# Value cells moved into their own pair of heads, and memory retrieval in 512 columns begun inside attention

### Which function is being tuned?

```python
q, k, v = x @ w_q.T, x @ w_k.T, x @ w_v.T
sigma = elu(q) + 1
a_mem = einsum('bsd,mde->mbse', sigma, memories)
raw   = einsum('bsd,md->mbs', sigma, memory_norms)
w     = softmax(raw.mean(-1), axis=0)                       # over the 4 memories
mem_out = einsum('mbse,mb->bse', a_mem / clip(raw)[..., None], w)
local   = causal_attention(q, k, v)                         # 16 heads
y = layernorm(x + (g * mem_out + (1 - g) * local) @ w_o.T)  # g = sigmoid(gate)
h = relu(bitlinear(y, w_up)) ** 2                           # ternary weights, 8 bit activations
out = layernorm(y + bitlinear(h, w_down))
```

### What was edited?

Value cells of a pair are made beside the first eight steps of the same pair, key cells of the next pair beside the last eight. Pair 0 no longer has its values ahead of attention, and pair 7 has value cells beside steps 112 to 119. Beside steps 123 to 129 the eight cells of the first memory's first 512 columns are made. Retrieval then goes memory by memory in blocks of 512 columns, from a ring of four buffers, with VectorE alone summing the four memories in place. 30 ternary pieces instead of 40 are made in attention, none from step 112 on; the other 34 follow in retrieval. The split of the magnitude sums shifts toward the query stage, the wait for the norms moves from the start of TensorE's program to their first use, and the output projection of the first rows begins with 12 of 16 chunks ahead of the last transposes.

```diff
-MAG_Q, MAG_KV = 32, 20
+MAG_Q, MAG_KV = 48, 14
-SUM_STEP, THR_STEP, PIECE_STEP = 41, 43, 46
+SUM_STEP, THR_STEP, PIECE_STEP, LAST_PAIR = 45, 47, 50, 112
+FIRST_MEM = {123: [0], 124: [1], 125: [2], 126: [3], 127: [4], 128: [5], 129: [6, 7]}
+def beside(step):
+    p, t = divmod(step, 16)
+    if step >= NSTEP or (t >= 8 and p == NPAIR - 1):
+        return [("m", 0, ss) for ss in FIRST_MEM.get(step, [])]
+    return [("v", p, t), ("v", p, 8 + t)] if t < 8 else [("k", p + 1, t - 8)]
-NA, NP = 40, 64
+NA, NP = 30, 64
...
-        membuf = [tile("membuf0", 128, M4 * NCK * 256, BF16, 0),
-                  tile("membuf1", 128, M4 * NCK * 256, BF16, 32768)]
+        ring = (0, 16384, 32768, 188416)
+        memt = [tile("mem%d" % i, 128, NCK * CH, BF16, at) for i, at in enumerate(ring)]
+        acc = [tile("acc0", 128, 8 * CH, F32, 49152), tile("acc1", 128, 8 * CH, F32, 81920)]
+        wstA = [tile("wstA0", 128, 2048, F32, 188416), tile("wstA1", 128, 2048, F32, 196608)]
+        wstM = [tile("wstM0", 128, 2048, F32, 163840), tile("wstM1", 128, 2048, F32, 73728)]
...
-            return NA + max(0, min(NP - NA, (NP - NA) * (n - 2) // 50))
+            return NA + max(0, min(NP - NA, (NP - NA) * (i - 4) // 96))
...
+            g.wait_ge(th_v, NA)
+            memory(0)
...
+            g.wait_ge(ac_mm, CELL["k", 7, 7] + 1)
+            sigma(range(0, 4))
+            g.wait_ge(s_mm, LAST_PAIR)
+            sigma(range(8, 12))
+            g.wait_ge(ac_mm, CELL["o", 55, 0] + 1)
+            sigma(range(12, 16))
             g.wait_ge(ac_mm, CELL["v", 7, 15] + 1)
+            sigma(range(4, 8))
+            for k in range(1, 16):
+                if k == 3:
+                    g.wait_ge(ac_mm, CELL["m", 0, 7] + 1)
+                elif k >= 5:
+                    g.wait_ge(m_mm, 8 * (k - 4))
+                memory(k)
             for ht in range(4):
-                g.wait_ge(m_mm, 56 if ht < 2 else 64)
+                g.wait_ge(m_mm, (8 * 12, 8 * 13, 8 * 14, 8 * 14)[ht])
...
+                if i + 2 == NA:
+                    sy.wait_ge(n_v, NSTEP)
+                    sy.wait_ge(ac_mm, len(CELL))
...
-            t.wait_ge(mn_in, 16)
             def raw(n):
                 oc, lc = QUNITS[n]
+                t.wait_ge(mn_in, 16)
...
+            def retrieve(k, ss, dst):
+                for dc in range(NCK):
+                    mm = t.matmul(dst[:, 0:CH], sigT[:, dc * OWN + ss * 128: dc * OWN + (ss + 1) * 128],
+                                  memt[mem_slot(k)][:, dc * CH:(dc + 1) * CH],
+                                  start=(dc == 0), stop=(dc == NCK - 1))
+                return mm
...
+                    else:
+                        t.wait_ge(sig_in, 256)
+                        t.wait_ge(mem_in[mem_slot(0)], mem_full(0))
+                        retrieve(0, n, free_cell(("m", 0, n))).then_inc(ac_mm, 1)
...
+            for i in range(120):
+                k, ss = divmod(i + 8, 8)
+                if ss == 0:
+                    t.wait_ge(mem_in[mem_slot(k)], mem_full(k))
+                if i >= 6:
+                    t.wait_ge(m_ev, i - 5)
+                retrieve(k, ss, ps[i % 6]).then_inc(m_mm, 1)
+                if k >= 4 and k % 4 == 0 and ss % 2:
+                    turned(k - 4 + ss // 2)
...
+            for ht in range(3):
+                t.wait_ge(m_ev, 117 + ht)
+                t.wait_ge(wo_in[ht], 64)
+                projected(0, ht, range(12))
+                if ht < 2:
+                    turned(12 + 2 * ht)
+                    turned(13 + 2 * ht)
...
-                for _ in range(min(2, 128 - mags)):
+                for _ in range(min(2 if step % 8 < 4 else 1, 128 - mags)):
...
+                if m == 0:
+                    v.tensor_scalar(sums, ps[i % 6][:, 0:CH], coef, None, ALU.mult).then_inc(m_ev, 1)
+                elif m < 3:
+                    v.scalar_tensor_tensor(sums, ps[i % 6][:, 0:CH], coef, sums, ALU.mult, ALU.add).then_inc(m_ev, 1)
+                else:
+                    if et:
+                        v.wait_ge(t_mm, 4 * et)
+                    v.scalar_tensor_tensor(mtok[:, ss * CH:(ss + 1) * CH], ps[i % 6][:, 0:CH], coef, sums,
+                                           ALU.mult, ALU.add).then_inc(m_ev, 1)
```

More of the change, by code:

```diff
@@ L42 @@
 NSTEP = 16 * NPAIR
-MAG_Q, MAG_KV = 32, 20
-SUM_STEP, THR_STEP, PIECE_STEP = 41, 43, 46
+MAG_Q, MAG_KV = 48, 14
[6 more added lines that the diff above has]
+    return [("v", p, t), ("v", p, 8 + t)] if t < 8 else [("k", p + 1, t - 8)]
 def cell_order():
-    cells = [("k", 0, n) for n in range(8)] + [("v", 0, n) for n in range(16)]
+    cells = [("k", 0, n) for n in range(8)]
     for step in range(NSTEP + 2):
-        p, t = divmod(step, 16)
-        if p < NPAIR - 1:
-            cells += [("k", p + 1, t)] if t < 8 else [("v", p + 1, 2 * t - 16), ("v", p + 1, 2 * t - 15)]
+        cells += beside(step)
         if step % 2 and step >= 3:
@@ L76, in build_program @@
     woB = dt("woB", [4 * 128, NCK * CH], F32, kind="ExternalInput")
-    memB = dt("memB", [32 * 128, NCK * 256], F32, kind="ExternalInput")
+    memB = dt("memB", [16 * 128, NCK * CH], F32, kind="ExternalInput")
     mnB = dt("mnB", [128, NCK * M4], F32, kind="ExternalInput")
@@ L141, in build_program @@
         sigT = tile("sigT", 128, NCK * OWN, BF16, 131072)
-        scrB1 = tile("scrB1", 128, 1024, F32, 163840)
-        scrB2 = tile("scrB2", 128, 1024, F32, 172032)
-        membuf = [tile("membuf0", 128, M4 * NCK * 256, BF16, 0),
-                  tile("membuf1", 128, M4 * NCK * 256, BF16, 32768)]
-        mtok = [tile("mtok0", 128, 8 * 256, BF16, 65536), tile("mtok1", 128, 8 * 256, BF16, 69632)]
-        wst = [tile("wst0", 128, 2048, F32, 188416), tile("wst1", 128, 2048, F32, 196608)]
+        ring = (0, 16384, 32768, 188416)
+        memt = [tile("mem%d" % i, 128, NCK * CH, BF16, at) for i, at in enumerate(ring)]
+        acc = [tile("acc0", 128, 8 * CH, F32, 49152), tile("acc1", 128, 8 * CH, F32, 81920)]
+        mtok = tile("mtok", 128, 8 * CH, BF16, 65536)
+        wstA = [tile("wstA0", 128, 2048, F32, 188416), tile("wstA1", 128, 2048, F32, 196608)]
+        wstM = [tile("wstM0", 128, 2048, F32, 163840), tile("wstM1", 128, 2048, F32, 73728)]
         tnb = tile("tnb", 128, 2048, BF16, 176128)
@@ L205, in build_program @@
         sw_in = [sem("sw_in%d" % i) for i in range(4)]
-        mem_in = [sem("mem_in0"), sem("mem_in1")]
+        mem_in = [sem("mem_in%d" % i) for i in range(4)]
         q_mm, q_cp, q_ev, q_relu, q_exp, raw_mm, raw_v = (
@@ L219, in build_program @@
         rawt_mm, coef_v = sem("rawt_mm"), sem("coef_v")
-        m_mm, m_s, m_v = (sem(n) for n in ("m_mm", "m_s", "m_v"))
+        m_mm, m_ev = sem("m_mm"), sem("m_ev")
         swred_v, swsc_v = sem("swred_v"), sem("swsc_v")
@@ L256, in piece, with pieces_m, mem_slot, mem_full @@
             return wdn8, wdnB, u, c * 2048
-        def pieces_m(n):
-            return NA + max(0, min(NP - NA, (NP - NA) * (n - 2) // 50))
+        def pieces_m(i):
+            return NA + max(0, min(NP - NA, (NP - NA) * (i - 4) // 96))
+        def mem_slot(k):
+            return k % 4 if k else 3
+        def mem_full(k):
+            return 16 * 4 * len([i for i in range(k + 1) if mem_slot(i) == mem_slot(k)])
         areas, last_in, before = [], {0: -1, 1: -1}, []
@@ L322, in pool_program, with memory @@
                 g.dma_start(vw[:], wvB.ap()[p * 128:(p + 1) * 128, :]).then_inc(v_in, 16)
-            g.wait_ge(ac_mm, CELL["v", 7, 15] + 1)
[L325 to L340, removed]
+            def memory(k):
+                for dq in range(4):
+                    g.dma_start(memt[mem_slot(k)][:, dq * 2048:(dq + 1) * 2048],
+                                memB.ap()[k * 128:(k + 1) * 128, dq * 2048:(dq + 1) * 2048]
+                                ).then_inc(mem_in[mem_slot(k)], 16)
@@ new lines, in sigma @@
+            def sigma(dcs):
+                for dc in dcs:
+                    g.dma_start(sigT[:, dc * OWN:(dc + 1) * OWN], sigd.ap()[dc * 128:(dc + 1) * 128, :]
+                                ).then_inc(sig_in, 16)
+            g.wait_ge(th_v, NA)
+            memory(0)
+            for i in range(3):
+                g.wait_ge(sig_st[i], 16 * len(range(i, 32, 3)))
+            g.wait_ge(ac_mm, CELL["k", 7, 7] + 1)
+            sigma(range(0, 4))
+            g.wait_ge(s_mm, LAST_PAIR)
+            sigma(range(8, 12))
@@ L342, in pool_program @@
+            g.wait_ge(ac_mm, CELL["o", 55, 0] + 1)
+            sigma(range(12, 16))
+            g.wait_ge(ac_mm, CELL["v", 7, 15] + 1)
+            sigma(range(4, 8))
[5 more added lines that the diff above has]
+                memory(k)
             for ht in range(4):
-                g.wait_ge(m_mm, 56 if ht < 2 else 64)
+                g.wait_ge(m_mm, (8 * 12, 8 * 13, 8 * 14, 8 * 14)[ht])
+                if ht == 3:
+                    g.wait_ge(m_ev, 24)
@@ L347, in pool_program @@
                                 ).then_inc(wo_in[ht], 16)
```

(139 more changed lines are left out.)

### Where does the old version spend its time?

The page is one execution under the profiler, slowest core; times in us unless marked ns, Lnnn a source line. Parts: engine busy times, 40 slices in busy tenths (PEclk is TensorE's granted clock), DMA queues, the critical chain, the costliest instruction groups (busy, mean ns, idle before and its releaser), DMA issues.

```text
span 2104.2 us, 35582 instructions; the slowest of 8 cores (2086.5 to 2104.2 us)
## 1 busy us (share of the span) xinstructions
PE 1953.9 (93%) x13786; PEld 1266.2 (60%) x13786; DVE 1008.3 (48%) x1483; ACT 676.1 (32%) x1087; POOL 80.5 (4%) x154
## 2 busy tenths in 40 slices
PE   3999998999999999953699999999799999999998
PEld 1444455767767768642588888888444444444443
DVE  1335537878476777754434544442266433232222
ACT  1333323655666666543311111111033323221000
POOL 3000000000000000020000000001100000000000
PEclk9999999999999999986799999999899999999999
DMA  9927558788246545479236677765653202032200
GB/s 156 182 63 213 151 131 266 206 223 240 78 126 183 149 146 142 150 156 252 83 74 159 164 172 167 169 140 121 129 189 123 81 1 81 21 140 80 81 40 40
DMA packets 63952, 287.66 MB, mean 137 GB/s; under 512 B 7723, under 2 KB 11948, under 8 KB 43692
## 3 DMA queue, kind: packets, MB, share of 16 engines
q0 software_dynamic: 20576, 121.66, 27.8%
q1 hardware_dynamic: 43212, 163.73, 23.9%
HBM read 323.13 MB, written 37.75 MB: 172 GB/s over the span
## 4 chain that ended last, share of the span: by engine, by line
PE 79%; DMA 11%; DVE 4%; issue 3%; ACT 2%; POOL 0%; DVEq 0%; SPq 0%; ACTq 0%; POOLq 0%
PE ps_all L617 21%; PE ps_all L460 11%; PE ps_all L695 11%; PE ps_all L678 10%; PE ps_all L489 8%; PE ps_all L479 8%; PE ps_all L531 3%; PE ps_all L546 3%; DMA wst<-wdnB 3%; PE ps_all L561 2%; DMA swst<-wdnB 2%; DMA swst<-wupB 2%; DMA yb<-x_own 2%; DMA mntb<-mnB 1%; DMA wos<-woB 1%
## 5 line engine op out<-in xcount | busy, mean ns | idle before, releaser
L617 PE MATMUL ps_all<-membuf,sigT 128*128 128x256 bf16 x4096 | 449.6, 273 | 0.0
L617 PEld LDWEIGHTS ps_all<-membuf,sigT 128*128 128x128 bf16 x4096 | 400.2, 98 | 46.0
L460 PE MATMUL ps_all<-xTb,wq 128*128 128x512 bf16 x1024 | 229.2, 382 | 32.6 <-DMA mntb<-mnB 32.6
L935 DVE TENSOR_REDUCE nmax<-ps_all 128x1 f32<-128x256 f32 (+7 forms) x128 | 173.6, 1356 | 142.1 <-PE ps_all L534 141.2
L479 PE MATMUL ps_all<-xTb,kw 128*128 128x512 bf16 x1024 | 233.4, 382 | 0.0
L489 PE MATMUL ps_all<-vw,xTb 128*128 128x256 bf16 x2048 | 232.9, 273 | 0.0
L678 PE MATMUL ps_all<-wup,xqT 128*128 128x512 fp8e4 x1024 | 227.3, 380 | 0.0
L695 PE MATMUL ps_all<-wdn,rqT 128*128 128x512 fp8e4 x1024 | 221.5, 379 | 0.0
L489 PEld LDWEIGHTS ps_all<-vw,xTb 128*128 128x128 bf16 x2048 | 198.0, 98 | 22.3
L770 ACT ACTIVATE pp<-ps_all,nmax 128x256 bf16<-128x256 f32 (+7 forms) x128 | 156.3, 1221 | 153.0 <-DVE nmax L935 152.4
L460 PEld LDWEIGHTS ps_all<-xTb,wq 128*128 128x128 bf16 x1024 | 98.0, 98 | 154.8 <-issue 43.2
(11 more groups left out here) (130 smaller groups left out, 1486.1 us busy)
## 6 DMA issues: line engine op xcount, KB each, us to landing
swst<-wupB SPq DMA_DIRECT2D x64, 512.0 KB, 4.9
swst<-wdnB SPq DMA_DIRECT2D x64, 512.0 KB, 4.9
wst<-wupB SPq DMA_DIRECT2D x32, 1024.0 KB, 6.7
wst<-wdnB SPq DMA_DIRECT2D x32, 1024.0 KB, 11.8
membuf<-memB POOLq DMA_DIRECT2D x32, 1024.0 KB, 25.7
wq<-wqB POOLq DMA_DIRECT2D x16, 512.0 KB, 50.1
xTb<-xB POOLq DMA_DIRECT2D x16, 512.0 KB, 56.8
kw<-wkB POOLq DMA_DIRECT2D x8, 1024.0 KB, 11.1
```

The source lines that it names most:

```text
L460: mm = t.matmul(ps[n % 4][:, 0:CH], wq[oc][:, dc * 128:(dc + 1) * 128], xTb[:, lc * 8192 + dc * CH: lc * 8192 + (dc + 1) * CH], start=(dc ...
L617: mm = t.matmul(ps[grp + m // 2][:, (m % 2) * 256:(m % 2) * 256 + 256], sigT[:, dc * OWN + ss * 128: dc * OWN + (ss + 1) * 128], membuf[bu ...
L935: v.tensor_reduce(nmax[:, c:c + 1], scores(step), AX.XY, ALU.max, negate=True).then_inc(mx_v, 1)
```

### How fast was the old version?

| | |
|---|---|
| Time, median of 3 runs | 2105.81 us (lowest 2105.02) |
| Profiled execution, its own time | 2105.7 us |
| Its span (slowest core; cores 2086.5 to 2104.2) | 2104.2 us |
| TensorE busy | 1953.9 us (93%) |
| VectorE busy | 1008.3 us (48%) |
| ScalarE busy | 676.1 us (32%) |
| Moved by DMA | 287.66 MB, mean 137 GB/s |

### What was expected?

TensorE was taken to bound the kernel nearly everywhere, except in the last pair of heads. The terms 70.5 + 14 + 14.6 + 4 - 8 - 10 gave about 85 us off: 2020 us, between 1998 and 2050.

### What happened to the run time?

Run time went down by 4.7%.

The changed kernel is faster: the ratio of its time to that of the kernel before is 0.9529 (95% interval 0.9499 to 0.9558). It took 2002.35 and 2008.83 us; in two further runs (2144.08 and 2153.24 us), as in some of the other kernels', the cores of one die were granted a lower clock, and such runs, and the cores of such a die, are left out of every time, ratio and trace that follows. The profiled execution took 2002.35 us; its slowest core is core 5, as before, with a span of 2000.8 us.

A forecast was written before the change was run, and what follows sets the result against it.

The forecast's parts named there:

- Waits and clock of the last pair: Last pair of heads: 70.5 us of waits for divided weights mostly filled, some 14 us from full clock, about 10 us given back.
- The bare steps and the late sigma load: End of attention: steps 120 to 122, left without filler cells, and the late load of sigma cost about 10 us.
- the 31.6 us of late fetches: Last pair: inside TensorE's 70.5 us, VectorE waits 31.6 us for ternary weight fetches, because memory and sigma loads fill the DMA engines.
- The strongest way to be slower: Retrieval runs short of DMA beside 34 ternary pieces: 10 us late on 15 blocks adds 150 us, about 2170; slower had 0.03.
- 512 columns: Retrieval: a 512-wide matmul costs 224 ns against 2 x 110 ns, so 1,920 of them cost 8 us more.
- Output projection: Around the output projection: waits of 9.6 and 2 us go, plus about 3 us of clock; 14.6 us in the sum.
- Start: Kernel start: TensorE no longer waits for the norms, but the next x chunk holds it; 4 us of 32.6 gained.

### Why was the prediction right, and where its terms were off?

The prediction said: TensorE is the limit except in the last pair, where it waits 70.5 us for divided weights; value and retrieval cells put there, and no ternary pieces, fill these waits; 85 us would come off. About 100 us came off, in the range and on the side forecast. **The main cause is the one named.** TensorE's waits for divided weights in the last pair fell from 70.5 to 5.3 us, and its clock in this stretch rose from 0.68 to 0.95. What each part does in the last pair was measured with kernels that have only some of them; the terms for the columns, the output projection and the start are read from the two traces, no run changed them alone.

- **Waits and clock of the last pair (70.5 + 14 - 10 us predicted).** Measured: 65.2 us of waits gone. The attention matmuls there kept TensorE busy for 46 us before; after, 88.6 less 29 of values and 28 of retrieval is about 31, so by this estimate some 15 us came from the clock. Together about 80 us instead of 74.5. The bare steps and the late sigma load, put at 10 us, cost 5.3 us of waits, all in the three bare steps; TensorE never waited for the load of sigma.
- **What the 70.5 us were.** The prediction told of the chain of scores, maximum, exponential and division and of the 31.6 us of late fetches inside it, without saying which part of the change removes which. With the pieces alone taken out of the last pair of the old kernel, 39.8 us stayed and the time fell to 0.9865 of the old kernel's. With the values alone moved there, 37.1 us stayed (0.9848). With both, 20.4 us stayed (0.9824). The retrieval cells beside the last steps take the rest: moved behind the scores in the changed kernel, they leave 20.3 us of waits and cost some 18 us of time. So the pieces and the values take away 31 and 33 us alone and 50 us together, an overlap of 14, and the retrieval cells the last 15.
- **The strongest way to be slower (retrieval running short of DMA beside 34 pieces) did not come about in the changed kernel, but it was a real one.** In the old retrieval, with 33 pieces and both pieces and values changed in attention, VectorE waited 45.5 us for late fetches on one core and the matmuls of retrieval took 15 us longer: attention ended 50 us earlier there, the whole only 40. In the new retrieval the DMA engines were 0.83 busy, 0.65 before, but TensorE waited 0.7 us, and not for VectorE. That six PSUM banks let VectorE fall further behind is not the reason: with three the kernel took 2005.1 us, the same. What is, the smaller loads or the wider spacing, stays open.
- **512 columns (8 us dearer predicted): the term with the wrong sign, and the largest error.** The price of 224 ns was taken from the query matmuls, of which the first 48 took 13.0 us where 48 later ones take 10.9, and which alternate with other matmuls. In retrieval itself, first after, then before (start us, us, line, count), 416 matmuls of 512 columns take 89.78 us to the next instruction, 215.8 ns each, and 704 of 256 columns 76.85 us, 109.2 ns each:

```profile
990.99 89.95 PE L553 MATMUL ps_all<-mem,sigT 128*128 128x512 bf16 x416 [0.73 <-ACT lsT L783]
1080.77 0.61 PE L644 MATMUL ps_all<-idb,mtok 128*128 128x128 bf16 x8
...
1035.88 77.02 PE L617 MATMUL ps_all<-membuf,sigT 128*128 128x256 bf16 x704
1112.73 0.61 PE L603 MATMUL ps_all<-idb,mtok 128*128 128x128 bf16 x8
```

  Two of the old matmuls cost 218.3 ns, so 1,920 of the new ones came about 5 us cheaper, 13 us from the term. The Trainium skill (TensorE: Matmul & The Clock Gate, section "Wait — 56ns, not 53.3ns?") states a fixed cost of about 2.5 ns on each warm matmul, and 215.7 ns for 512 columns; an estimate from that page for two of 256 columns is 218.3 ns. The trace agrees with both.
- **Output projection (14.6 us predicted).** Its waits of 9.6 and 2.0 us are gone, and its 512 matmuls take 112.0 instead of 116.4 us (the granted clock of its first 19 us was 0.84 before, and 1.00 over the whole stage after): 16.0 us together. A further 2.8 us of waiting before the last transposes went as well.
- **Start (4 us predicted): nothing was left of it.** TensorE's first matmul moved from 32.6 to 13.8 us, but the chunks of x held it, as the prediction had said: it waited 25.7 us for them, 13.8 before its first matmul and 7.5 before the one at 47.0 us, where the granted clock was 0.50 up to 50 us and 16 matmuls took 5.41 us instead of 3.63:

```profile
47.00 5.41 PE L494 MATMUL ps_all<-xTb,wq 128*128 128x512 bf16 x16 [7.48 <-DMA xTb<-xB]
```

  At 72 us the changed kernel was 0.9 us ahead. Later in the stage TensorE waited 2.0 us for VectorE's sigma, beside which more magnitude sums are now made (2.4 and 2.9 us in the two kernels that take over this split and the moved values but start as before, none in the kernel before), and the first key cell came 1.3 us later than before.
- **Not foreseen: 15.5 us at the start of attention.** With the first pair's values gone from ahead of it, attention begins 28 us earlier, and VectorE still has its magnitude sums to do ahead of the first maximum. They are held by their own loads, as this group from 300 to 330 us of the changed kernel shows (busy, mean ns, idle before):

```profile
L881 DVE TENSOR_REDUCE swpart<-swst 128x1 f32<-128x1024 f32 x14 | 16.9, 1218 | 14.3 <-DMA swst<-wupB 14.1
```

  The first maximum came at 322.67 us, for scores made at 302.7. ScalarE waited for it with the exponential, and only after that did it empty the value cells whose place TensorE was waiting for:

```profile
323.17 0.47 ACT L820 ACTIVATE pp<-ps_all,nmax 128x256 bf16<-128x256 f32 x1 [17.85 <-DVE nmax L973]
```

  In the kernel before the 28 us of value cells hid this; there TensorE waited 6.9 us in the same place. All cores show it (12.0 to 16.3 us), and so do the two kernels in which the values were moved and retrieval was left as it was (13.9 and 13.8 us), while the kernel with only the pieces taken out does not.

The sum was 13 us too low (2020 us predicted, about 2007 by the measured ratio), and part of this nearness is luck. The columns (13), the last pair (6) and the output projection with the wait ahead of it (4) were put some 23 us too low; the start (5) and steps 0 to 111, which the prediction left alone and which became 6.8 us longer, some 12 us too high.

### What carries over to other kernels?

A stretch without filler work shows twice: as waits, and as a lower clock for the work that is left; both come back when independent matmuls are placed there, and it is worth cutting a later stage so that its first part can start inside an earlier one (here 18 us). Ask of a wait that holds several causes what each part of a change removes: a queue of its own (late fetches on an engine that works in order) and a chain without cover need different cures. Work that is moved out of the way must be followed to where it lands: the same pieces cost 15 us in one form of the next stage and nothing in another.

### What did the runs show of the hardware?

TensorE fell to the lower of its two clock levels (1.2 of 2.4 GHz) after two bare steps, whose waits were 1.8 and 1.6 us: its granted clock was 1.00 from 930 to 939 us, 0.50 from 942.2 to 950, and 1.00 again from 952.5, within the first retrieval cell. In the changed kernel's timeline 16 output matmuls of one shape take 1.80 us in one place and 3.36 us in the other (start us, us, line, count, idle before):

```profile
904.46 1.80 PE L602 MATMUL ps_all<-pt,vv 128*128 128x256 bf16 x16
...
942.25 0.37 PE L586 MATMUL ps_all<-idb,pp 128*128 128x128 bf16 x2 [1.57 <-DVE pp L941]
942.62 3.36 PE L602 MATMUL ps_all<-pt,vv 128*128 128x256 bf16 x16
...
950.20 4.41 PE L553 MATMUL ps_all<-mem,sigT 128*128 128x512 bf16 x16
...
955.76 3.62 PE L553 MATMUL ps_all<-mem,sigT 128*128 128x512 bf16 x16
```

A ternary fetch of one queue lands later beside the memory loads of another. For the same 1,024 KB the median was 6.6 us from 600 to 900 us of the kernel before, where no memory load ran, 18.7 us in its last pair, and 7.6 us in the new retrieval (core 5 of both; up to 11.9 us on the other cores). The Trainium skill (Trainium Kernel Development and Optimization, section "Key Constraints") says that DMAs issued from the Sync, Scalar and GpSimd queues all run on the same 16 DMA engines and interleave; these landing times agree.
